# Query and output weights folded into the key and value tables on chip, and the last attention spread over eight steps

## The chip, the cores and the metric

The kernel runs on one core of one Trainium2 chip. The metric is the device time of one execution in microseconds (us). The engines are TensorE (PE; its weight loads are listed as PEld), VectorE (DVE), ScalarE (ACT), GpSimd (POOL) and SyncE (SP), which issues most of the transfers.

## What is computed

The reference is a small network over 128 sequences of 128 tokens, 64 wide, all in float32. Each token's vector is a sum of rows of three hashed n-gram tables; then come a plain attention, a routed feed-forward part, a channel attention with an MLP, and last a product-key memory whose results feed an attention. Each part is added to what goes in. The change concerns the last part:

```python
q = (x @ Wq).reshape(b, n, HEADS, DIM) * DIM ** (-0.5)        # 8 heads, 64 wide
kv_scores, indices = _pk(x, Wq_pk, pk_keys)                   # 16 of 4096 rows a head, softmax over them
k = einsum('bnhk,bnhkd->bnhd', kv_scores, keys_table[ind])
v = einsum('bnhk,bnhkd->bnhd', kv_scores, values_table[ind])
sim = einsum('bihd,bjhd->bhij', q, k)                         # then a causal mask
out = einsum('bhij,bjhd->bhid', softmax(sim), v)
return out.reshape(b, n, HEADS * DIM) @ Wo
```

Keys and values enter linearly, so for each head a table of keys times the head's `Wq` and of values times the head's rows of `Wo` gives the same scores and the same sum over heads.

## The kernel before

The work goes in groups of two sequences (`PAIR`), 64 groups. Each engine has a program of its own, and all of them run `body(i)` for i from -2 to 64, written out at both ends and as a hardware loop (`Fori`) for 1 to 61. A body has 64 steps t; what each engine does in a step is written out by hand, and semaphores tie the engines. In body i four groups are in work at once:

- the front (`front`, `key_sims`) of group i+2, one front step in every second step t: everything before the product-key memory;
- the choice of table rows (`select`) of group i+1 on VectorE, one head in eight steps. Heads 0 to 3 are gathered: VectorE works out row numbers (`row_index`, L921 to L928), GpSimd issues 16 indirect gathers for each of the 8 pairs of a head and a sequence (`head_rows`, L466), ScalarE scales the rows (L674), and TensorE adds them up by transposing them (`weighted_sum`, L1344). A ring of four buffers (`rows`, `RING`) holds the gathered rows. Heads 4 to 7 are dense: their table, 32 tiles of 128 rows a head, lies on chip (`table`, loaded by one transfer at L405), and `codes`, `bars_for`, `dense_pairs` (L1308, L1310), `dense` (L654) and `dense_sum` (L1321) weigh all rows of it, one pair of tiles a step;
- the last attention (`queries`, `scores`, `back`) of group i, 16 blocks b (8 heads, 2 sequences), one in four steps (`BACK_STEPS`).

A block of the last attention goes through these stages, stage s in step 4b + s, in two PSUM banks (`turn_ps`) that alternate:

- 0: TensorE multiplies `x4T_cur` by the head's query weights (L1358), once the addition of block b-2 is made (`y_added`).
- 1: ScalarE copies the queries (`qhT`); TensorE then transposes keys and values (L1372), forms the scores (L1373) and adds the mask (L1374).
- 2: ScalarE copies the value rows (`v_rows`), VectorE takes the negated maximum (L999).
- 3: ScalarE takes the exponential (L700), VectorE the reciprocal of its sum (L1003).
- 4: TensorE transposes the probabilities (L1382), VectorE copies them (`b_probsT`, L1007).
- 5: TensorE multiplies by the values (L1386), VectorE copies the head's output (`headT`, L1011).
- 6: TensorE multiplies by the output weights (L1390), VectorE divides and adds (L1021).

So stages 1 to 6 have hand-overs within one step. In a step TensorE does, in this order: `codes`, `back`, `dense_pairs`, `scores`, `dense_sum`, `queries`, `weighted_sum`, the front. VectorE does `select`, then `back`, then `codes`, then `bars_for` for two steps ahead, which may run ahead of TensorE's `dense_pairs` by about a step. Body -2 has only the front of group 0; body -1 has the front of group 1 and the choice of rows of group 0, with the first dense pair in step 24. TensorE waits for the table's transfer at the start of body -1.

Of the kernel before, what the change touches and what calls it, by code (L numbers as in the profile page):

```python
# [15 lines left out]
PAIR = 2  # L16
# [32 lines left out]
STEPS = 64  # L49
UNIT_STEPS = STEPS // HEADS  # L50
# [58 lines left out]
def tower(nc, x, emb2, emb3, emb4, attn_w, wi_aug, route, wr, br, ws, bs, wo_ffn, bo, qkv_aug, norm_gb,  # L109
          fc1_aug, fc2, bfc2, wq_pk, pk_keys, wq, kv_table, dense_table, wo, const, stage, out):  # L110
    ctx = ExitStack()
    with ctx:
# [11 lines left out]
        piece_dram = nc.dram_tensor("piece_dram", (2, KEYS * PIECES, COLS), BF16).ap()  # L124
        code_dram = nc.dram_tensor("code_dram", (2, KEYS, COLS), BF16).ap()
# [18 lines left out]
        wq_sb = sb("wq_sb", [DIM, HEADS * DIM])  # L144
        wo_sb = sb("wo_sb", [DIM, HEADS, DIM])
# [109 lines left out]
        qhT = [sb(f"qhT{p}", [DIM, TOK]) for p in range(2)]  # L255
# [6 lines left out]
        headT = [sb(f"headT{p}", [DIM, TOK]) for p in range(2)]  # L262
# [16 lines left out]
        const_loaded, stage_loaded, tables_loaded = sem("const_loaded"), sem("stage_loaded"), sem("tables_loaded")  # L279
# [30 lines left out]
        q_ps_ready, qhT_ready, v_ready, v_copied = sem("q_ps_ready"), sem("qhT_ready"), sem("v_ready"), sem("v_copied")  # L310
        b_neg_ready, b_probs_ready = sem("b_neg_ready"), sem("b_probs_ready")
        b_pT_ps_ready, b_pT_ready = sem("b_pT_ps_ready"), sem("b_pT_ready")
        headT_ps_ready, headT_ready = sem("headT_ps_ready"), sem("headT_ready")
# [46 lines left out]

        def tile_count(g, d, k):

            return TILES * (DENSE * g + d) + k + 1

        def iterations(eng, body):
# [5 lines left out]
            for i in (GROUPS - 2, GROUPS - 1, GROUPS):  # L371
# [3 lines left out]
                       (gb_sb, norm_gb), (fc1_sb, fc1_aug), (fc2_sb, fc2), (bfc2_sb, bfc2), (wq_pk_sb, wq_pk),  # L375
                       (wq_sb, wq), (wo_sb, wo)]
# [6 lines left out]
        def _(sp):  # L383
# [15 lines left out]

            sp.wait_ge(experts_ready, 1)  # L400
            sp.dma_start(expert_table.rearrange("(e p) c -> p e c", p=128), experts).then_inc(experts_stored, 16)
            sp.wait_ge(experts_stored, 16)
            sp.wait_ge(hashT_ready, 1)
            sp.wait_ge(consts_set, 1)
            sp.dma_start(table[:, :, :, :].rearrange("p a b d -> p (a b d)"), dense_table).then_inc(tables_loaded, 16)  # L405
# [58 lines left out]
        def _(pool):  # L464
# [17 lines left out]
            def head_rows(g, q):  # L482
# [5 lines left out]
                for k in range(TOP):  # L488
                    gather(rows[:, q % RING, k, :], kv_table, row_index[:, q // PAIR, q % PAIR, k:k + 1]).then_inc(rows_loaded[q % RING], 16)

            def body(i):
                for q in range(SUMS):
# [13 lines left out]
        def _(act):  # L506
# [179 lines left out]
            def back(g, b, stage):  # L686
                n = BACKS * g + b
                p = b % 2
                if stage == 1:
                    act.wait_ge(q_ps_ready, n + 1)  # L690
                    hold(act, g)
# [11 lines left out]
            def body(i):  # L703
                for t in range(STEPS):
# [5 lines left out]
                    if valid(i):  # L710
                        back(i, t // BACK_STEPS, t % BACK_STEPS)
# [761 lines left out]
```

## Time and profile before

| | before |
|---|---|
| median of 3 runs | 13419.29 us (13409.72 to 13426.66) |
| profiled execution | 13413.44 us |
| its span, first to last instruction | 13411.6 us |
| mean granted TensorE clock | 0.898 |
| PE, PEld busy | 11085.9, 7591.7 us |
| DVE busy | 9703.7 us |
| ACT busy | 7347.5 us |
| POOL busy | 8773.5 us |

Busy time leaves out waits, branches, drains and the issuing of transfers. The durations come from the one profiled execution. The span is what is cut into windows; the 1.8 us around it belong to the execution.

### The profile page before, as it was taken

What the parts mean: (1) busy time and instruction counts of PE and PEld (TensorE: products, weight loads), DVE (VectorE), ACT (ScalarE), POOL (GpSimd) and SP (SyncE); (2) the same over time, 40 slices, a digit from 0 to 9 for tenths busy, and PEclk for the clock granted to TensorE, in tenths of its full rate; (3) what the DMA queues carried; (4) which work ended last, traced back from release to release, by engine and by line L of the source; (5) the groups of instructions that cost most, each with busy time, mean ns of one, the idle gap of its engine ahead of it and who ended that gap; (6) DMA issues with size and microseconds to landing.
All of it is one profiled execution on the core that took longest, in us unless ns stands there. A gap on an engine that the chain in (4) does not pass through costs nothing.

```text
span 13411.6 us, 274905 instructions
## 1 busy us (share of the span) xinstructions
PE 11085.9 (83%) x54665; PEld 7591.7 (57%) x55683; DVE 9703.7 (72%) x47162; ACT 7347.5 (55%) x23105; POOL 8773.5 (65%) x8651
## 2 busy tenths in 40 slices
PE   5888888888888888888888888888888888888888
PEld 3555555555555555555555555555555555555555
DVE  5777777777777777777777777777777777777776
ACT  3555555555555555555555555555555555555555
POOL 4766666666666666666666666666676666666666
PEclk8988899899898898988989988889888998889898
DMA  4443434344343443434443444344434443443443
GB/s 113 102 100 98 102 97 102 97 101 100 97 102 97 102 100 100 100 98 100 100 100 100 101 99 103 98 100 101 100 100 100 99 103 98 101 100 100 102 99 89
DMA packets 1313854, 1340.32 MB, mean 100 GB/s; under 512 B 276201, under 2 KB 1139405, under 8 KB 1278989
## 3 DMA queue, kind: packets, MB, share of 16 engines
q1 hardware_dynamic: 1034268, 761.16, 22.4%
q0 software_dynamic: 277744, 558.79, 17.2%
q8 instruction: 646, 10.58, 0.3%
q14 instruction: 1196, 9.79, 0.3%
HBM read 1241.17 MB, written 77.74 MB: 98 GB/s over the span
## 4 chain that ended last, share of the span: by engine, by line
PE 48%; DVE 29%; issue 11%; DVEq 6%; ACT 5%; ACTq 0%; DMA 0%; SPq 0%; POOL 0%
PE dense_ps L1321 16%; PE pair_ps L1310 5%; PE kv_ps L1344 5%; DVE tile_store L985 4%; PE pair_ps L1308 4%; PE turn_ps L1390 3%; PE turn_ps L1373 2%; DVE onehot L925 2%; DVE onehot L922 2%; DVE bars L844 2%; DVE pos L860 2%; DVE rest L862 2%; DVE tile_store L980 2%; PE turn_ps L1386 1%; DVEq L921 1%
## 5 line engine op out<-in xcount | busy, mean ns | idle before, releaser
L466 POOL DMA_INDIRECT rows<-in_kv_table,row_index x8192 | 8324.1, 1016 | 4351.0 <-issue 3081.6
L1321 PE MATMUL dense_ps<-pair_weight,table 128*128 128x256 f32 x16384 | 4806.6, 420 | 0.7 <-ACT pair_weight L654 0.7
L654 ACT ACTIVATE pair_weight<-pair_ps 128x512 f32<-128x512 f32 x4096 | 2441.0, 596 | 2842.4 <-PE pair_ps L1310 2745.4
L1321 PEld LDWEIGHTS dense_ps<-pair_weight,table 128*128 128x128 f32 x16384 | 3113.1, 211 | 364.6 <-ACT pair_weight L654 1.7
L674 ACT ACTIVATE rows<-rows,weight 128x128 f32<-128x128 f32 x8192 | 2806.2, 394 | 15.8 <-DMA rows<-in_kv_table,row_index 6.0
L1310 PE MATMUL pair_ps<-tile_store,sel 96*128 96x256 bf16 x8192 | 1712.5, 293 | 148.3 <-issue 129.9
L844 DVE TENSOR_TENSOR bars<-rankB,countB 128x1024 bf16<-128x1024 bf16 x2048 | 1404.5, 686 | 37.3 <-issue 10.1
L1308 PE MATMUL pair_ps<-bars,barred 128*128 128x512 bf16 x3078 | 1304.2, 424 | 52.1 <-issue 38.2
L1310 PEld LDWEIGHTS pair_ps<-tile_store,sel 96*128 96x128 bf16 x8192 | 858.4, 105 | 657.8 <-issue 192.4
L1344 PE MATMUL kv_ps<-C,rows 128*128 128x128 f32 x8192 | 1176.1, 290 | 0.0
L1344 PEld LDWEIGHTS kv_ps<-C,rows 128*128 128x128 f32 x8192 | 996.9, 149 | 155.1 <-issue 104.2
L1021 DVE SCALAR_TENSOR_TENSOR y_sum<-turn_ps,b_rsum,y_sum 128x64 f32<-128x64 f32 x768 | 214.2, 279 | 1036.1 <-PE turn_ps L1390 1002.5
L1390 PE MATMUL turn_ps<-wo_sb,headT 64*128 64x64 f32 x2048 | 503.1, 331 | 521.4 <-DVE headT L1011 521.4
L508 ACT ACTIVATE kvT<-kv_ps 128x128 f32<-128x128 f32 x512 | 141.9, 277 | 1323.5 <-PE kv_ps L1344 1323.5
L1386 PE MATMUL turn_ps<-b_probsT,v_rows 128*64 128x128 f32 x2048 | 458.0, 307 | 469.4 <-DVE b_probsT L1007 469.3
L1390 PEld LDWEIGHTS turn_ps<-wo_sb,headT 64*128 64x128 f32 x2048 | 354.8, 216 | 860.4 <-issue 827.8
L985 DVE TENSOR_TENSOR tile_store<-tile_store 128x2048 int16<-128x2048 int16 (+3 forms) x1024 | 674.7, 659 | 81.3 <-issue 0.9
L1308 PEld LDWEIGHTS pair_ps<-bars,barred 128*128 128x128 bf16 x4096 | 406.6, 99 | 499.1 <-issue 314.0
L1003 DVE RECIPROCAL b_rsum<-b_sum 128x1 f32<-128x1 f32 x1024 | 162.5, 159 | 643.1 <-ACT b_probs L700 634.0
L1386 PEld LDWEIGHTS turn_ps<-b_probsT,v_rows 128*64 128x64 f32 x2048 | 203.5, 140 | 676.2 <-issue 635.3
L1382 PE MATMUL turn_ps<-C,b_probs 128*128 128x128 f32 x1024 | 311.2, 304 | 286.0 <-issue 137.2
L1373 PE MATMUL turn_ps<-kvT,qhT 64*128 64x128 f32 x2048 | 546.0, 350 | 0.0
(204 smaller groups left out, 16870.3 us busy)
## 6 DMA issues: line engine op xcount, KB each, us to landing
tile_store<-z_dram SPq DMA_DIRECT2D x512, 512.0 KB
tile_store<-piece_dram SPq DMA_DIRECT2D x2048, 96.0 KB
rows<-in_kv_table,row_index POOLq DMA_INDIRECT x8192
rankB<-code_dram SPq DMA_DIRECT2D x2048, 64.0 KB
countB<-code_dram SPq DMA_DIRECT2D x2048, 32.0 KB
piece_dram<-pieces SPq DMA_DIRECT2D x256, 192.0 KB
code_dram<-code SPq DMA_DIRECT2D x256, 64.0 KB
emb<-in_emb,index_cur POOLq DMA_INDIRECT x390
```

The costliest lines, as they stand in the source:

```text
L466: return nc.gpsimd.indirect_dma_start(out=dst, out_offset=None, in_=table, in_offset=bass.IndirectOffsetOnAxis(ap=index, axis=0))
L654: nc.scalar.activation(pair_weight[:, k % 2, :], pair_ps[k % 2][:, :], ACT.Exp).then_inc(pair_weight_ready, 1)
L674: last = nc.scalar.activation(rows[:, q % RING, k, :], rows[:, q % RING, k, :], ACT.Copy, scale=weight[:, h, s, k:k + 1])
L844: v.tensor_tensor(bars[:, k // 2 % 2, :, :], rankB[d % 2][:, jb:jb + 4, :], countB[d % 2][:, k // 4:k // 4 + 1, :].broadcast_to([128, 4, C ...
L985: v.tensor_tensor(distance[d % 2][:, 0:width, :], distance[d % 2][:, 0:width, :], distance[d % 2][:, width:2 * width, :], ALU.min)
L1308: mm(ps[:, :], barred[:, :], bars[:, k // 2 % 2, 2 * (k % 2):2 * (k % 2) + 2, :].rearrange("p a t -> p (a t)"), start=True, stop=False)
L1310: last = mm(ps[:, COLS * jh:COLS * (jh + 1)], sel[:, jh, :], tiles[d % 2][:, k, :], start=False, stop=(jh == 1))
L1321: last = mm(dense_ps[:, 0:COLS], table[:, d, 2 * k + jh, :], pair_weight[:, k % 2, COLS * jh:COLS * (jh + 1)], start=(k == 0 and jh == 0), ...
L1344: last = mm(sum_ps, rows[:, q % RING, k, :], ident, start=(k == 0), stop=(k == TOP - 1), is_transpose=True)
L1373: mm(score_ps[p], qhT[p][:, :], kvT[0:DIM, h, s, :], start=True, stop=False)
L1386: mm(turn_ps[p][0:DIM, 256:384], v_rows[p][:, :], b_probsT[p][:, :], start=True, stop=True).then_inc(headT_ps_ready, 1)
L1390: mm(y_ps[p], headT[p][:, :], wo_sb[:, BACK_HEADS[b // PAIR], :], start=True, stop=True).then_inc(y_ps_ready, 1)
```

## The change

Query and output weights are no longer applied to tokens. In body -2 ("the fold pass") TensorE multiplies every tile of 128 table rows by a 128x128 matrix that holds the head's `Wq` (scaled) and `Wo` on its diagonal (`fold`, laid in the memory of `kvT`). The table is now passed in transposed (`tables_t`); SP loads it in 16 chunks of 16 tiles into the ring `rows`. ScalarE copies each bank of four folded tiles: those of heads 0 to 3 go to two buffers (`folded`, in the memory of `tile_store`), from which SP stores them to a DRAM table `folded_dram` that the gathers then read; those of heads 4 to 7 go to `table` directly. GpSimd waits for the stores at the head of body -1, TensorE for the last copy. The one transfer of the dense table is gone, and so are the loads of `wq` and `wo` as they were.

In the last attention the query product, its copy, the head product and its copy are gone. The scores come from `x4T_cur` and the folded keys directly, at the end of stage 0; the last product multiplies the probabilities by the folded values. The order is now: 0 transpose and scores (TensorE), 1 `v_rows` copy (ScalarE), 2 maximum (VectorE), 3 exponential (ScalarE), 4 transpose (TensorE), 5 `b_probsT` copy (ScalarE, no longer VectorE) and reciprocal (VectorE), 6 last product (TensorE), 7 a drain and the addition (VectorE). The scores of block b still wait for the addition of block b-2.

```diff
+CHUNK = 16
+CHUNKS = HEADS * SLOTS // CHUNK
+BANK_TILES = 4
...
+        def back_at(i, t, lag):
+            t -= lag
+            g = i + t // STEPS
+            t %= STEPS
+            return g, t // BACK_STEPS, t % BACK_STEPS + lag
... SP
+            sp.wait_ge(fold_cleared, 1)
+            sp.dma_start(fold[0:DIM, :, 0:DIM], wq_t).then_inc(fold_loaded, 16)
+            sp.dma_start(fold[DIM:128, :, DIM:2 * DIM], wo).then_inc(fold_loaded, 16)
+            for c in range(RING):
+                load_chunk(c)
             sp.wait_ge(experts_ready, 1)
             sp.dma_start(expert_table.rearrange("(e p) c -> p e c", p=128), experts).then_inc(experts_stored, 16)
-            sp.dma_start(table[:, :, :, :].rearrange("p a b d -> p (a b d)"), dense_table).then_inc(tables_loaded, 16)
+            for c in range(CHUNKS):
+                if c + RING < CHUNKS:
+                    sp.wait_ge(fold_ps_ready, (c + 1) * CHUNK // BANK_TILES)
+                    load_chunk(c + RING)
+                if c < CHUNKS // 2:
+                    sp.wait_ge(fold_copied, (c + 1) * CHUNK // BANK_TILES)
+                    sp.dma_start(folded_dram[c * CHUNK * 128:(c + 1) * CHUNK * 128, :].rearrange("(k p) d -> p k d", p=128),
+                                 folded[c % 2]).then_inc(fold_stored[c % 2], 16)
... GpSimd
-                    gather(rows[:, q % RING, k, :], kv_table, row_index[...])
+                    gather(rows[:, q % RING, k, :], folded_dram, row_index[...])
... ScalarE
-                if stage == 1:
-                    act.wait_ge(q_ps_ready, n + 1)
-                    copy(qhT[p][:, :], turn_ps[p][0:DIM, 384:512]).then_inc(qhT_ready, 1)
-                elif stage == 2:
+                if stage == 1:
                     act.wait_ge(v_ready, n + 1)
                     copy(v_rows[p][:, :], turn_ps[p][:, DIM:2 * DIM]).then_inc(v_copied, 1)
+                elif stage == 5:
+                    act.wait_ge(b_pT_ps_ready, n + 1)
+                    copy(b_probsT[p][:, :], turn_ps[p][:, 128:256]).then_inc(b_pT_ready, 1)
+            def fold_copy(t):
+                act.wait_ge(fold_ps_ready, t + 1)
+                ...
+                copy(dst, pair_ps[t % 2][:, :].rearrange("p (k d) -> p k d", k=BANK_TILES)).then_inc(fold_copied, 1)
... VectorE
-                elif stage == 3:
+                elif stage == 5:
                     v.reciprocal(b_rsum[p][:, :], b_sum[p][:, :])
-                elif stage == 4:
-                    v.tensor_copy(b_probsT[p][:, :], turn_ps[p][:, 128:256]).then_inc(b_pT_ready, 1)
-                elif stage == 5:
-                    v.tensor_copy(headT[p][:, :], turn_ps[p][0:DIM, 256:384]).then_inc(headT_ready, 1)
-                elif stage == 6:
+                elif stage == 7:
+                    dve.drain()
... TensorE, scores
                 if some(n - 1):
                     pe.wait_ge(y_added, n - 1)
-                mm(turn_ps[b % 2][0:DIM, 384:512], wq_sb[:, h * DIM:(h + 1) * DIM], x4T_cur[...]).then_inc(q_ps_ready, 1)
-                mm(score_ps[p], qhT[p][:, :], kvT[0:DIM, h, s, :], start=True, stop=False)
+                mm(score_ps[p], x4T_cur[:, TOK * s:TOK * (s + 1)], kvT[0:DIM, h, s, :], start=True, stop=False)
... TensorE, back
-                elif stage == 5:
+                elif stage == 6:
                     pe.wait_ge(b_pT_ready, n + 1)
-                    mm(turn_ps[p][0:DIM, 256:384], v_rows[p][:, :], b_probsT[p][:, :]).then_inc(headT_ps_ready, 1)
-                elif stage == 6:
-                    mm(y_ps[p], headT[p][:, :], wo_sb[:, BACK_HEADS[b // PAIR], :]).then_inc(y_ps_ready, 1)
+                    mm(y_ps[p], b_probsT[p][:, :], v_rows[p][:, :]).then_inc(y_ps_ready, 1)
+            def fold_tiles(t):
+                if t >= 2:
+                    pe.wait_ge(fold_copied, t - 1)
+                pe.wait_ge(chunk_loaded[c % RING], 16 * (c // RING + 1))
+                for k in range(BANK_TILES):
+                    tile = t * BANK_TILES + k
+                    last = mm(pair_ps[t % 2][:, 128 * k:128 * (k + 1)], chunks[c % RING][:, tile % CHUNK, :], fold[:, tile // SLOTS, :])
+                last.then_inc(fold_ps_ready, 1)
```

## Rows read from the trace of the kernel before

**Rows 1.** The page, busy us (share of the span) and instructions of each engine.
```profile
PE 11085.9 (83%) x54665; PEld 7591.7 (57%) x55683; DVE 9703.7 (72%) x47162; ACT 7347.5 (55%) x23105; POOL 8773.5 (65%) x8651
```

**Rows 2.** Busy time by stretch of eight steps, one round, from the span's start.
```profile
core 0: us, PE busy (x) PEld busy (x) DVE busy (x) ACT busy (x) POOL busy (x), PEclk, DMA share, GB/s
6301.50:6332.40 30.90, 24.02 (x112) 15.66 (x113) 16.30 (x98) 14.62 (x46) 23.66 (x24) 0.83 0.27 68
6332.40:6358.70 26.30, 20.68 (x100) 13.94 (x101) 23.28 (x97) 13.17 (x46) 7.55 (x8) 0.87 0.44 113
...
sum 208.30, PE 173.69 PEld 118.66 DVE 151.26 ACT 114.65 POOL 136.55; mean PE 21.71 PEld 14.83 DVE 18.91 ACT 14.33 POOL 17.07
```

**Rows 3.** The start: timeline, one window, one transfer (count, us to landing).
```profile
65.32 0.17 DVE L772 COPY index_cur<-index_all 128x8 int32<-128x8 int32 x1 [31.99 <-DMA expert_w<-expert_table,index_cur]
...
130.05 0.60 DVE L857 MAX8 top<-sims 128x8 f32<-128x64 f32 x4 [5.24 <-ACT sims L508]
...
60.00:130.00 70.00, 35.88 (x102) 22.48 (x102) 14.14 (x70) 16.06 (x42) 6.61 (x7) 1.00 0.07 23
...
table<-in_dense_table SPq DMA_DIRECT2D x1, 22.5
...
6004.11 0.73 PEld L1321 LDWEIGHTS dense_ps<-pair_weight,table 128*128 128x128 f32 x4
```

**Rows 4.** The chain of waits around 6402: start us, us, what.
```profile
6401.67 0.99 DVE onehot L925
...
6404.06 0.40 PE turn_ps L1390 x2
```

**Rows 5.** Waits of the same round: who for whom, us, times, longest.
```profile
DVE y_sum L1021 <- PE turn_ps L1390: 22.9, 7, 5.5
...
PE turn_ps L1386 <- DVE b_probsT L1007: 8.1, 4, 5.0
PE turn_ps L1390 <- DVE headT L1011: 7.8, 3, 3.2
...
PE turn_ps L1372 <- ACT qhT L508: 4.1, 4, 2.8
PE kv_ps L1287 <- ACT kvT L508: 3.8, 4, 1.0
```

**Rows 6.** GpSimd: all row gathers (busy us, mean ns, idle before), one loop start.
```profile
L466 POOL DMA_INDIRECT rows<-in_kv_table,row_index x8192 | 8324.1, 1016 | 4351.0 <-issue 3081.6 <-DVE row_index L928 1269.1 <-PE kv_ps L1344 0.3
...
6404.82 0.99 POOL L466 DMA_INDIRECT rows<-in_kv_table,row_index  x1 [10.24 <-issue]
```

**Rows 7.** Groups of the last attention and one drained group, whole span.
```profile
L1358 PE MATMUL turn_ps<-x4T_cur,wq_sb 64*64 64x128 f32 x2048 | 449.7, 300 | 0.0
L1386 PE MATMUL turn_ps<-b_probsT,v_rows 128*64 128x128 f32 x2048 | 458.0, 307 | 469.4 <-DVE b_probsT L1007 469.3
L1390 PE MATMUL turn_ps<-wo_sb,headT 64*128 64x64 f32 x2048 | 503.1, 331 | 521.4 <-DVE headT L1011 521.4
...
L1007 DVE COPY b_probsT<-turn_ps 128x128 f32<-128x128 f32 x1024 | 286.3, 280 | 8.1 <-PE turn_ps L1382 8.1
L1011 DVE COPY headT<-turn_ps 64x128 f32<-64x128 f32 x1024 | 277.7, 271 | 240.6 <-PE turn_ps L1386 239.9
...
L895 DVE MAX8 best<-pairs 128x8 f32<-128x50 f32 x1024 | 166.6, 204 | 46.7 <-issue 0.2
```

**Rows 8.** Clock: one window, and two pieces of the chain.
```profile
6308.00:6318.00 10.00, 9.76 (x33) 6.10 (x34) 6.60 (x43) 4.28 (x13) 7.82 (x8) 0.59 0.20 52
...
6310.60 1.81 PE dense_ps L1321 x4
...
6415.94 0.92 PE dense_ps L1321 x4
```

More of the change, by code:

```diff
@@ L261, in tower @@
         b_probsT = [sb(f"b_probsT{p}", [TOK, TOK]) for p in range(2)]
-        headT = [sb(f"headT{p}", [DIM, TOK]) for p in range(2)]
+        fold = kvT[:, :, 0, :]
+        chunks = [rows[:, r, :, :] for r in range(RING)]
+        folded = [b[:, :, :].rearrange("p a t -> p (a t)").bitcast(F32).rearrange("p (c d) -> p c d", c=CHUNK) for b in tile_store]
         y_sum = sb("y_sum", [TOK, PAIR, DIM])
@@ L488, in head_rows @@
                 for k in range(TOP):
-                    gather(rows[:, q % RING, k, :], kv_table, row_index[:, q // PAIR, q % PAIR, k:k + 1]).then_inc(rows_loaded[q % RING], 16)
+                    gather(rows[:, q % RING, k, :], folded_dram, row_index[:, q // PAIR, q % PAIR, k:k + 1]).then_inc(rows_loaded[q % RING], 16)
             def body(i):
+                if isinstance(i, int) and i == -1:
+                    for p in range(2):
+                        pool.wait_ge(fold_stored[p], 16 * CHUNKS // 4)
+                    pool.wait_ge(fold_ps_ready, CHUNKS * CHUNK // BANK_TILES)
                 for q in range(SUMS):
@@ L709, in body @@
                             codes(i + 1, d, stage)
-                    if valid(i):
-                        back(i, t // BACK_STEPS, t % BACK_STEPS)
+                    if isinstance(i, int) and i == -2:
+                        fold_copy(t)
+                    for lag in (4, 0):
+                        g, b, stage = back_at(i, t, lag)
+                        if valid(g):
+                            back(g, b, stage)
                     g, d, k = dense_at(i, t)
@@ L1036, in _ @@
             v.memset(keys_sb[:], 0.0).then_inc(keys_cleared, 1)
+            v.memset(kvT[:], 0.0).then_inc(fold_cleared, 1)
             v.memset(ones_row[:, :], 1.0)
@@ L1407, in body @@
                         codes(i + 1, t // 16, t % 16)
[L1408 to L1413 removed]
+                    if isinstance(i, int) and i == -2:
+                        fold_tiles(t)
+                    for lag in (4, 0):
+                        g, b, stage = back_at(i, t, lag)
+                        if valid(g):
+                            back(g, b, stage)
                     g, d, k = dense_at(i, t)
@@ L1416, in body @@
                         dense_pairs(g, d, k)
-                    if stage == 1 and valid(i):
-                        scores(i, b)
                     g, d, k = dense_at(i, t - 1)
@@ L1421, in body @@
                         dense_sum(g, d, k)
-                    if stage == 0 and valid(i):
-                        queries(i, b)
+                    if t % BACK_STEPS == 0 and valid(i):
+                        scores(i, t // BACK_STEPS)
                     g, q, r = scale_at(i, t - UNIT_STEPS)
```

95 lines of the change are left out of this document (47 added, 48 removed).

## The prediction

> **What bounds the kernel now.** I began with the busy shares of the page [rows 1]. No engine is full: TensorE 83%, VectorE 72%, ScalarE 55%. So the question is who waits for whom, and where. One round of the main loop (64 steps, one pair of sequences) cut into eight stretches of eight steps [rows 2] (the first two of the eight and their sum stand there) shows two kinds that alternate. In the first of the two TensorE is the fuller (24.02 of 30.90 us, VectorE 16.30), in the second VectorE (23.28 of 26.30, TensorE 20.68). Over the four of the first kind TensorE is busy 84.8 us of 99.6, over the four of the second VectorE 95.0 of 108.7. The round is 208.3 us; I use 207.5 as the mean over the run, an estimate of mine: the span less the 130 us of the start [rows 3], over 64.
>
> The chain of waits goes the same way [rows 4]: it runs through VectorE in the index search (L925), crosses to TensorE at L1390, and stays on TensorE until the next search. The waits of the same round [rows 5] say how tightly the two are tied. VectorE waits 22.9 us for the last product of the attention (L1390); with that for ScalarE's exponential, its loop's end and small ones it is some 40 us, so that it is really occupied about 168 us of the 208 (its 151 busy plus drains and issue). TensorE waits 8.1 us for `b_probsT`, 7.8 for `headT`, 4.1 for `qhT`, all of them copies between matmuls of the last attention, and 3.8 for the `kvT` copy that frees a bank. Each of these hand-overs falls within a step or between neighbouring ones, so the engine that is ahead is held every step.
>
> GpSimd has a floor of its own. 8192 + 390 + 65 gathers of 1.016 us [rows 6], each followed by 0.30 us of issue (3081.6 less 64 x 10.24, over 8128), and once a round 10.24 us in place of it at the loop's start: a round has 135 gathers, 135 x 1.316 + 9.9 = 187.6 us. It now waits 1269 us in all for row numbers, 20 a round [rows 6], which fits 207.5 less 187.6.
>
> **The change, part by part.**
> *TensorE work.* Gone are the query product (L1358, 449.7 us) and the head product (L1386, 458.0) [rows 7]; the last product now multiplies probabilities by 64 folded value columns, and I price it like L1390 (331 ns a pass, two passes). So 908 us go, 14.2 a round, 7 of them in the four stretches where TensorE is the fuller.
> *VectorE.* The copies `b_probsT` (286.3) and `headT` (277.7) go [rows 7]: 564 us, 8.8 a round, 4.9 with their gaps in the four stretches where VectorE is the fuller. A drain is added before each of 1024 additions. A drain of this kernel costs some 46 ns as idle time (46.7 us before the 1024 MAX8 of L895 [rows 7]), so 0.7 us a round, on the path only in VectorE's stretches: 0.4.
> *ScalarE.* It loses the `qhT` copy of 64x128 and takes the `b_probsT` copy of 128x128, which cost VectorE about the same as its own 64x128 one (280 and 271 ns [rows 7]): nothing. With 55% busy it also covers that the copy waits at its head of queue for TensorE's transpose of the step before; behind it stand the `pair_weight` exponentials, which TensorE needs a step later. Without that cover it would cost up to the 2.8 us of a wait a few times a round.
> *Hand-overs.* Scores, `v_rows`, maximum, exponential, transpose, copy, product and addition now lie one step apart or two. The 20 us of TensorE waits [rows 5] lose their cause. What takes their place: scores of block b wait for the addition of block b-2, which is now in the step just before instead of two before. Behind that wait stand TensorE's weighted sums and front products, and for those ScalarE waits. So the two engines may still differ by about a step, and no more.
> *Sum for a round.* Limits today: VectorE's stretches 95.0 x 168/151.3 = 105.5; TensorE's 84.8 + 5.2 of gaps that stay (the `kvT` wait and issue) = 90.0; together 195.5 against 208.3, so 12.8 us are lost to the coupling. Limits after: 105.5 - 4.9 + 0.4 = 101.0 and 90.0 - 7.0 = 83.0, together 184.0. Of the 12.8 I keep three quarters, 9, since the one-step tie stays and the front's in-step hand-overs (L763 to L1145) are not touched: 193.0 a round. That is above GpSimd's 187.6, so that floor is not reached, but nearly. Gain 207.5 - 193.0 = 14.5, times 64 = 928 us. The bounds: all coupling loss gone is 184, held at 187.6 by GpSimd, a gain of 19.9 x 64 = 1274; nothing but the removed work, each engine's in its own stretches (908 x 99.6/208.3 = 434 and 564 x 108.7/208.3 = 294), is 728.
>
> *The fold pass.* Body -2 today runs only the first front, from 65.3 to about 130 us [rows 3]. It now also has 64 fold tiles of four f32 products, 8 weight loads and 8 passes. TensorE's nearest: the 128x128 f32 loads of L1321, 0.73 us for four, so 1.46 a tile, 93 us for 64. Two tiles and the front's own share (35.9 us of matmul over 27 front steps [rows 3], 1.3) make 4.2 us per two steps: 27 x 4.2 + 10 x 1.46 = 129 against today's 65, plus 10 or so of hand-overs that aren't covered. ScalarE's copies of the banks, one a step, hide in the 45% that it is idle [rows 1]. The chunk transfers hide as well: 8.4 MB of table took 22.5 us [rows 3], so 16 loads of 1.05 MB are about 45 us and the 8 stores, in 512 B rows, some more, of 130. The first front waited 32 us for an expert gather that ran beside that transfer and started at 65.3 [rows 3]; I take 9 us off that, and 3 on for the fold weights that VectorE waits for ahead of the hashes. Net +70. Lower bound: the tiles fill TensorE's idle half first, 93 - 34 - 6 = +50. Upper: nothing overlaps, 93 - 6, and a third of the tiles runs at the slow rate of [rows 8], +120. GpSimd's wait for the stores is at the head of body -1, where it would wait for row numbers for 13 steps anyway; SP's code transfers stand behind its stores, and these end with chunk 7, half a body early.
>
> Sum: 13413.4 (the profiled execution; its span is 13411.6, the median of the runs 13419.3, 6 us more) - 928 + 70 = 12555.
>
> **The clock, and what the skill says.** Four dense passes take 0.92 us on the chain at full rate, and 1.81 in a stretch with granted clock 0.59 that follows a wait of TensorE for `b_probsT`, 5.0 us the longest [rows 5, 8]: mostly 1.2 GHz instead of 2.4. Over the run the clock is 0.898. The Trainium skill (TensorE: Matmul & The Clock Gate, HAM oscillation) says that idle gaps bring the slow rate back, and by it a TensorE with less to do could lose part of what it saves; the trace agrees that slow stretches follow waits. It is the last rival below, priced from rows.
> The trace has TensorE busy 83% and its loads 57% [rows 1]. The Trainium skill (Perfetto Trace Analysis, Identifying the Most-Contended Engine) takes loads, not matmuls, as the measure for TensorE; by it VectorE and GpSimd are nearer their limit than TensorE, and the gain would be the small one.
>
> **Rivals.**
> *GpSimd's floor* (0.17): the coupling loss vanishes and gathers bind, 187.6 a round: 13413 - 1274 + 70 = 12209, from 12150 to 12400. For it: 187.6 stands close under 193. Against: the tie of one step.
> *Only the work goes* (0.19): the waits move to `y_added` and to the exponential, 728 + 0: 13413 - 728 + 70 = 12755; between 12700 and 12970. For it: VectorE's stretches don't change their order.
> *Hardly a gain* (0.09): VectorE's chain binds in all stretches, and only its 564 us x 108.7/208.3 less the drains, or less still, come back: 13413 - 270 + 70 = 13210, from 12970 to 13390.
> *Slower* (0.04): the clock. If TensorE's own stretches ran at the slow rate, their 77.7 us would grow towards twice that. It decides when they lose what the round gains, 14.5 less 70/64, or 13.4 us: when a sixth more of them is slow. At a third more the round is 219 us and the time 13413 + 730 + 70, 14200. Against: three of the waits that come before slow stretches go.
> *My forecast* (0.50): 12400 to 12700. The rest (0.01) is no change: within 0.2%, 27 us, which is about what a measurement of this kernel can tell from none. That the fold doesn't do its work is excluded by the code: both products are gone from the loop.
>
> The range 12150 to 12970 leaves out about 1 in 7 above and next to nothing below. Faster 0.95, same 0.01, slower 0.04.
>
> **What would show it.** Right: no L1358 and L1386 products; TensorE busy near 10200 us plus the fold; waits for VectorE's copies gone and a new, smaller one before the scores; the round by GpSimd's loop starts near 193; GpSimd waits for row numbers down to 5 us a round; body -1 starting some 70 us later than at 130 [rows 3]. Wrong: if the round is 187.6 with GpSimd never waiting, the floor was the story; if scores wait for L1021 over 10 us a round, the one-step tie was dearer; if the clock's mean is under 0.85, the clock.

## The result and the profile after

The changed kernel takes 12257.86 us (median of 3 runs, 12240.76 to 12260.88) against 13419.29: ratio 0.913, 95% interval 0.911 to 0.915. The profiled execution took 12260.88 us with a span of 12259.0. It is faster, and the time lies inside the range; but it is 297 us below the forecast of 12555, outside the forecast's own 12400 to 12700, and in the band of the rival "GpSimd's floor" (12209 worked out). So the question for the experiments was whether that rival's mechanism is the cause. It is not.

The busy line of the page of the changed kernel, to be read beside [rows 1]:
```profile
PE 9865.3 (80%) x52099; PEld 7158.7 (58%) x52099; DVE 9259.5 (76%) x45115; ACT 7308.5 (60%) x23169; POOL 9081.4 (74%) x8651
```
No engine is full by its busy time here either. VectorE shows 444 us less, TensorE 1221 less with the fold in it (the page of before lacks 1018 of its matmuls, 54665 against 55683 loads, so the two PE sums compare only roughly); GpSimd shows 308 more for the same gathers. The mean granted clock is 0.906 after 0.898.

One round of the changed kernel by stretch of eight steps, first two stretches and sum (compare [rows 2]; sum 208.30 there):
```profile
core 0: us, PE busy (x) PEld busy (x) DVE busy (x) ACT busy (x) POOL busy (x), PEclk, DMA share, GB/s
6339.10:6368.50 29.40, 22.12 (x105) 14.88 (x105) 17.57 (x114) 14.43 (x46) 22.39 (x24) 0.84 0.33 83
6368.50:6392.50 24.00, 16.14 (x94) 11.79 (x93) 20.52 (x75) 13.52 (x46) 18.59 (x17) 0.94 0.62 149
...
sum 188.00, PE 150.78 PEld 109.23 DVE 144.71 ACT 113.58 POOL 141.01; mean PE 18.85 PEld 13.65 DVE 18.09 ACT 14.20 POOL 17.63
```
The mean round, taken from one copy of `x4T_next` to the next over the loop, went from 207.5 to 188.7 us.

Where the 1152.6 us between the two spans went can be summed exactly from the first and the last maximum of the similarities. VectorE's MAX8 on `sims`, kernel before (count, duration ns min/median/max, first to last start in us):
```profile
L857 DVE MAX8 top<-sims x2048: 193/208/229, 130.1 to 13282.2; 128x8 f32<-128x64 f32 x187
```
The same instruction of the changed kernel:
```profile
L910 DVE MAX8 top<-sims x2048: 193/209/229, 152.8 to 12136.7; 128x8 f32<-128x64 f32 x187
```
The start is 22.7 us longer (152.8 against 130.1 [rows 3]), the rounds 13152.1 - 11983.9 = 1168.2 shorter, the tail 129.4 - 122.3 = 7.1 shorter.

Waits of the changed kernel over the whole span (engine, line, what it waited for: us in total, times, longest):
```profile
POOL rows L494 <- issue: 2767.7, 8171, 5.1
PEld turn_ps L1420 <- issue: 1222.9, 607, 6.4
ACT pair_weight L686 <- PE pair_ps L1355: 1107.2, 1424, 3.1
PE turn_ps L1420 <- ACT b_probs L728: 1016.6, 375, 6.1
ACT b_probs L728 <- DVE b_neg L1052: 923.3, 260, 4.8
...
DVE b_neg L1052 <- ACT v_rows L540: 523.7, 261, 11.0
...
DVE y_sum L1067 <- PE turn_ps L1424: 386.4, 254, 3.2
...
POOL rows L494 <- DVE row_index L981: 138.0, 21, 75.4
```
GpSimd's wait for row numbers went from 1269 us [rows 6] to 138, of which 75 stand before the first gather. This view misses a part of it. The gather of [rows 6] with 10.24 us of idle time, put down to `issue` there and called a loop start, is not at the loop's start: it is the first gather of the third pair, 32 gathers behind the branch. VectorE's last operation on that pair's row numbers ends at 6403.73, and the gather starts at 6404.82:
```profile
6402.74 0.99 DVE L928 TENSOR_REDUCE row_index<-onehot 128x16 int32<-128x800 f32 x1
```
Over the rounds 5 to 59 this distance is 1.09 us in every one, and 1.07 in the changed kernel, however long the idle time was. So it is a wait for VectorE. The view of who waited for the row numbers counts it (us, times), in the kernel before and in the changed one:
```profile
  POOL rows L466: 1833.8, 170
```
```profile
  POOL rows L494: 359.2, 80
```
Without the first gather's wait that is some 28 us a round before and 4.4 now.

VectorE's wait for the last product, 22.9 us in the round of [rows 5] and 1324.1 in the whole run before, is 386 us now, 6 a round. The largest wait of TensorE is now the transpose's for the exponential, and its cause is one line lower: the exponential waits for VectorE's maximum.

The groups of the last attention and GpSimd's gathers (busy us, mean ns | idle before), to be read beside [rows 6, 7]:
```profile
L494 POOL DMA_INDIRECT rows<-folded_dram,row_index x8192 | 8619.4, 1052 | 2905.7 <-issue 2767.7 <-DVE row_index L981 138.0
...
L1411 PE MATMUL turn_ps<-kvT,x4T_cur 64*128 64x128 f32 x2048 | 565.9, 361 | 0.0
L1424 PE MATMUL turn_ps<-v_rows,b_probsT 128*128 128x64 f32 x2048 | 388.5, 274 | 314.6 <-ACT b_probsT L540 309.2 <-issue 4.8
...
L1410 PE MATMUL turn_ps<-C,kvT 128*128 128x128 f32 x1024 | 320.1, 313 | 15.2 <-DVE y_sum L1067 10.4 <-issue 4.4 <-DVE out_sb L1067 0.4
...
L540 ACT ACTIVATE b_probsT<-turn_ps 128x128 f32<-128x128 f32 x1024 | 273.1, 267 | 5.8 <-PE turn_ps L1420 5.1
```
The query and the head product are gone. L1410, the transpose that opens `scores`, is what waits for the addition: the one-step tie, for which the forecast kept a large part of the coupling loss, shows as 10.8 us of idle time in the whole run.

### The profile page after: what moved, and what is told of

It reads as the page before. It is cut to its first block, busy times and chain, and to the rows that moved or that the text cites. A ratio compares the mean times of both kernels' runs of the same rounds, so it can differ in the third digit from the quotient of the medians.

```text
span 12259.0 us, 263925 instructions
## 1 busy us (share of the span) xinstructions
PE 9865.3 (80%) x52099; PEld 7158.7 (58%) x52099; DVE 9259.5 (76%) x45115; ACT 7308.5 (60%) x23169; POOL 9081.4 (74%) x8651
## 4 chain that ended last, share of the span: by engine, by line
DVE 35%; PE 34%; issue 14%; DVEq 8%; POOL 4%; ACT 3%; DMA 2%; ACTq 0%; SPq 0%; POOLq 0%
PE dense_ps L1366 12%; DVE tile_store L1038 5%; DVE onehot L975 4%; DVE onehot L978 4%; PE pair_ps L1353 4%; PE kv_ps L1389 4%; POOL rows L494 3%; PE pair_ps L1355 3%; DVE tile_store L1033 3%; DVE bars L897 2%; DVE pairs L941 2%; PE turn_ps L1411 2%; DVEq L974 2%; DMA tile_store<-z_dram 1%; DVE pos L924 1%
## 5 line engine op out<-in xcount | busy, mean ns | idle before, releaser
L494 POOL DMA_INDIRECT rows<-folded_dram,row_index x8192 | 8619.4, 1052 | 2905.7 <-issue 2767.7
L1366 PE MATMUL dense_ps<-pair_weight,table 128*128 128x256 f32 x16384 | 4665.8, 411 | 2.0 <-ACT pair_weight L686 2.0
L1353 PE MATMUL pair_ps<-bars,barred 128*128 128x512 bf16 x4096 | 1699.3, 415 | 332.6 <-DVE bars L897 292.6
L728 ACT ACTIVATE b_probs<-turn_ps,b_neg 128x128 f32<-128x128 f32 x1024 | 372.5, 364 | 923.4 <-DVE b_neg L1052 923.3
L1420 PEld LDWEIGHTS turn_ps<-C,b_probs 128*128 128x128 f32 x1024 | 155.3, 152 | 1285.3 <-issue 1222.9
L1353 PEld LDWEIGHTS pair_ps<-bars,barred 128*128 128x128 bf16 x4096 | 445.2, 109 | 569.0 <-issue 435.4
L1038 DVE TENSOR_TENSOR tile_store<-tile_store 128x2048 int16<-128x2048 int16 (+3 forms) x1024 | 674.7, 659 | 77.7 <-issue 0.4
L1052 DVE TENSOR_REDUCE b_neg<-turn_ps 128x1 f32<-128x128 f32 x1024 | 290.3, 283 | 525.9 <-ACT v_rows L540 523.7
L1424 PE MATMUL turn_ps<-v_rows,b_probsT 128*128 128x64 f32 x2048 | 388.5, 274 | 314.6 <-ACT b_probsT L540 309.2
L1424 PEld LDWEIGHTS turn_ps<-v_rows,b_probsT 128*128 128x128 f32 x2048 | 363.3, 205 | 431.7 <-issue 371.9
L1411 PE MATMUL turn_ps<-kvT,x4T_cur 64*128 64x128 f32 x2048 | 565.9, 361 | 0.0
L494 POOL DMA_INDIRECT emb<-in_emb,index_cur x390 | 400.2, 1026 | 207.5 <-issue 118.3
L975 DVE TENSOR_TENSOR onehot<-best_pos,C 128x800 f32<-128x800 uint32 x512 | 509.7, 995 | 44.0
```

Of the source, the lines that this page charges most:

```text
L494: return nc.gpsimd.indirect_dma_start(out=dst, out_offset=None, in_=table, in_offset=bass.IndirectOffsetOnAxis(ap=index, axis=0))
L975: v.tensor_tensor(onehot[:, :, :], best_pos[:, s, :].unsqueeze(2).broadcast_to(shape), iota.unsqueeze(1).broadcast_to(shape), ALU.is_equal)
L1038: v.tensor_tensor(distance[d % 2][:, 0:width, :], distance[d % 2][:, 0:width, :], distance[d % 2][:, width:2 * width, :], ALU.min)
L1353: mm(ps[:, :], barred[:, :], bars[:, k // 2 % 2, 2 * (k % 2):2 * (k % 2) + 2, :].rearrange("p a t -> p (a t)"), start=True, stop=False)
L1366: last = mm(dense_ps[:, 0:COLS], table[:, d, 2 * k + jh, :], pair_weight[:, k % 2, COLS * jh:COLS * (jh + 1)], start=(k == 0 and jh == 0), ...
L1411: mm(score_ps[p], x4T_cur[:, TOK * s:TOK * (s + 1)], kvT[0:DIM, h, s, :], start=True, stop=False)
```

## The experiments

Each kernel is the changed one with the edit shown; small edits that only follow from it are left out. Times are medians; each ratio is to runs of the kernel before on the same chip (13426 to 13431 us there), with its 95% interval. The changed kernel was not run beside them: it has 0.913 [0.911, 0.915] against runs of 13419 us, so a difference to its 12258 us of under some 40 us tells nothing by itself.

**Is it GpSimd?** `g14`:
```diff
-                for k in range(TOP):
+                for k in range(TOP - 2):
                     gather(rows[:, q % RING, k, :], folded_dram, ...)
```


> The changed kernel with 14 instead of 16 row gathers for each of the eight pairs of a round (the last two rows of each buffer keep old data; leaves out an eighth of the gathered sum's terms). 16 gathers of about 1.35 us less a round, 21.6 us. Theory 'GpSimd is the bound' (it waits only 1 us of 188.7 a round): the time falls until the coupling of TensorE and VectorE stops it; if that lies at the 184 us of the prediction's limits, 64 x 4.7 = 300 us less, about 11960; it could fall more, at most 21.6 x 64 = 1380. Rival 'TensorE and VectorE bind, GpSimd only happens to be full': no change, 12258 within 25 us.

Measured 12201.6 us (12181 to 12228), 0.909 [0.907, 0.910]: 56 us less, for some 21 us less work of GpSimd in each round. The mean round is 188.5 against 188.7. Of the 58 us between the two profiled executions 34 lie between the first and the last maximum of `sims`, the others at the start and the end. Its waits on GpSimd:
```profile
POOL rows L494 <- issue: 2129.1, 6981, 0.3
POOL rows L494 <- DVE row_index L981: 1932.9, 187, 73.0
```
GpSimd now idles 30 us a round, and the round moves by 0.2 us. The floor's number agreed with the result, its mechanism did not.

**How much is folding, how much spacing?** `tight` keeps the fold and puts the hand-overs as near as they were:
```diff
@@ VectorE
+                elif stage == 4:
+                    dve.wait_ge(b_pT_ps_ready, n + 1)
+                    v.tensor_copy(b_probsT[p][:, :], turn_ps[p][:, 128:256]).then_inc(b_pT_ready, 1)
-                elif stage == 7:
+                elif stage == 5:
@@ TensorE, last product
-                elif stage == 6:
+                elif stage == 5:
```


> Folding alone: both products and the head copy are gone, but the hand-overs stand as close as before (scores in stage 1, values copied and maximum in 2, exponential and reciprocal in 3, transpose and VectorE's copy in 4, product and addition in 5). By the prediction's terms only the removed work comes back, 728 us less the start's 23: 12710, without VectorE's second copy some 130 more, 12850. Theory 'the one-step hand-overs gave the larger part': at or above 12700. Rival 'the removed work gave nearly all': under 12450.

Measured 12889.1 us (12887 to 12899), 0.960 [0.958, 0.962]; mean round 198.8. Folding with the old distances gives 540 us, the distances with the copy moved to ScalarE another 631. By `dve_copy` below about 120 of these belong to the copy's engine; the rest, some 510, goes with the distances, the place of `scores` in its step and the drain, which were not taken apart. Two of its waits:
```profile
PE turn_ps L1419 <- ACT b_probs L728: 1012.5, 385, 6.1
...
PE turn_ps L1423 <- DVE b_probsT L1056: 826.3, 389, 7.3
```
The second is 309.2 in the changed kernel. The first is as long there, so the distances neither made nor removed it.

`pe_work` has the distances and puts both removed products back, into places that nobody reads:
```diff
+                mm(turn_ps[p][0:DIM, 384:512], attn_w_sb[0:DIM, 0, :], x4T_cur[:, TOK * s:TOK * (s + 1)], start=True, stop=True)
                 nc.tensor.transpose(turn_ps[p][:, 0:2 * DIM], kvT[:, h, s, :], ident)
@@
+                    mm(turn_ps[p][0:DIM, 256:384], v_rows[p][:, :], b_probsT[p][:, :], start=True, stop=True)
                     mm(y_ps[p], b_probsT[p][:, :], v_rows[p][:, :], start=True, stop=True).then_inc(y_ps_ready, 1)
```


> The changed kernel with its new spacing and the removed TensorE work put back: a 64x64 product of x4T_cur with some weights before each block's scores, and the product of values and probabilities before the last one; nobody waits for either. 908 us of matmul. Theory 'only TensorE's own stretches pay', the prediction's rule: about half, 7 us a round, 450 us more, 12700. Rival 'TensorE has 35 us of waits a round that take it in': under 12350. Rival 'it is on the path everywhere': 900 more, 13150.

Measured 12723.3 us (12712 to 12725), 0.948 [0.946, 0.949]: +465 us. Its busy line:
```profile
PE 10787.8 (85%) x56195; PEld 7449.1 (59%) x56195; DVE 9260.2 (73%) x45115; ACT 7346.1 (58%) x23169; POOL 8892.3 (70%) x8651
```
TensorE has 922 us more to do and half of it, 465, reaches the time. The forecast's sum had 434 of 908.

`dve_copy` gives the copy of the probabilities back to VectorE, at its new distance:
```diff
@@ ScalarE
-                elif stage == 5:
-                    act.wait_ge(b_pT_ps_ready, n + 1)
-                    copy(b_probsT[p][:, :], turn_ps[p][:, 128:256]).then_inc(b_pT_ready, 1)
@@ VectorE, stage 5
+                    dve.wait_ge(b_pT_ps_ready, n + 1)
+                    v.tensor_copy(b_probsT[p][:, :], turn_ps[p][:, 128:256]).then_inc(b_pT_ready, 1)
```


> The changed kernel with the copy of the transposed probabilities on VectorE in stage 5 instead of ScalarE. 286 us more on VectorE, about as much less on ScalarE. Theory 'VectorE's own stretches pay': half, 2.3 us a round, 150 us more, 12410; with the copy behind the choice of rows in its step, and a step between it and the product, up to 250. Rival 'VectorE has slack': within 25 us of 12258.

Measured 12376.5 us (12353 to 12387), 0.921 [0.920, 0.923]: +119 us for a copy that took 286 in [rows 7]. It is VectorE that has to be spared, not ScalarE.

**The fold pass.** `nofold` gathers from the table as passed in and loads the old 8.4 MB table; it leaves `Wq` and `Wo` out of the computation:
```diff
-                    gather(rows[:, q % RING, k, :], folded_dram, row_index[...])
+                    gather(rows[:, q % RING, k, :], kv_table, row_index[...])
-                    if isinstance(i, int) and i == -2:
-                        fold_tiles(t)
```


> The changed kernel without the fold pass: the dense table comes by one transfer and the gathers read the table as passed in, as in the kernel before; weights are left out of the computation altogether. The start by the traces is 23 us shorter before than after (first row gather at 159.1 and 182.1). Theory 'the fold costs only its place in body -2': 23 to 30 us less, 12230. Rival 'my price of 70 was right and something else gained': 70 us less, 12190. Rival 'gathers from the folded table are dearer' (mean 1052 against 1016 ns): 135 x 36 ns x 64 = 310 us less, 11950, with the mean back at 1016.

Measured 12230.5 us, 0.911 [0.909, 0.912]: 27 us less, which the times alone can't tell from none. The traces can: the first maximum of `sims` stands at 131.1 us here and at 152.8 in the changed kernel, so the pass costs some 22 us. Gathers from the old table take 1042 ns here, near the 1052 of the changed kernel and not the 1016 of [rows 6], so most of the longer time does not come from the folded table.

**Can the wait for the exponential be ordered away?** Three orders were tried. `max_first` takes VectorE's maximum ahead of the search in its step:
```diff
+                    g, b, stage = back_at(i, t, 0)
+                    if stage == 2 and valid(g):
+                        back(g, b, stage)
                     if valid(i + 1):
                         select(i + 1, u, j)
```


> The changed kernel with VectorE's maximum (stage 2) ahead of the choice of rows in its step instead of behind it. TensorE waits 1017 us for the exponential before its transpose, and ScalarE 923 for the maximum before that. Theory 'this wait is the tie that binds in VectorE's stretches': several us a round come back, 3 to 5, 12258 - 250 = about 12000. Rival 'GpSimd's 187.7 us a round hold it': no more than 1 us a round, 12200 or above. Rival 'TensorE only waits elsewhere then (scores for the addition, pairs for the bars)': within 25 us of 12258.

Measured 12397.2 us (12387 to 12403), 0.923 [0.922, 0.925]: 139 us slower. Its waits:
```profile
ACT pair_weight L686 <- PE pair_ps L1357: 1886.0, 1601, 4.0
PEld pair_ps L1355 <- issue: 1063.3, 958, 3.2
PE pair_ps L1355 <- DVE bars L897: 871.8, 535, 3.2
```
`late_transpose` moves the transpose a step on:
```diff
-                if stage == 4:
+                if stage == 5:
                     pe.wait_ge(b_probs_ready, n + 1)
```


> The changed kernel with TensorE's transpose of the probabilities in stage 5 instead of 4, so two steps behind the exponential; ScalarE's copy then follows in the same step. Theory 'the wait for the exponential binds': TensorE may run a step further ahead, 2 to 4 us a round less, 12000 to 12130. Rival 'the copy in the same step costs ScalarE and TensorE as much': within 50 us of 12258 or above.

Measured 12361.5 us (12358 to 12367), 0.921 [0.919, 0.922]: 104 us slower. Its waits:
```profile
PEld pair_ps L1353 <- issue: 1360.9, 535, 6.4
PE pair_ps L1353 <- DVE bars L897: 1242.7, 482, 6.1
```
In both the wait for the exponential, 1017 us before, has left the top of the list, and the wait for VectorE's `bars` stands there instead (293 us in the changed kernel, L1353). `bars_first` then favours `bars`:
```diff
+                    g, d, k = dense_at(i, t + 2)
+                    if k % 2 == 0 and valid(g):
+                        bars_for(g, d, k)
                     for lag in (4, 0):
                         g, b, stage = back_at(i, t, lag)
```


> The changed kernel with VectorE's comparison (bars, 0.69 us, every other step) ahead of the maximum and the addition of the last attention in its step, not behind them. The maximum waits 0.51 us on average for the copy of the values, and the comparison stands behind that wait. If the waits of TensorE for the comparison (292.6 us in all) and VectorE's idle time ahead of the maximum (525.9 us) both cost, they are filled here: some 3 us a round less by the two-fifths rule, so that the round comes to GpSimd's list at 187.7, about 12200 us. Rival: the maximum comes 0.2 to 0.7 us later, the wait of TensorE for the exponential grows from 1017 us by as much as the one for the comparison falls or by more, and the time is the same or up to 100 us longer, as in the two orders tried before.

Measured 12302.1 us (12284 to 12310), 0.916 [0.915, 0.918]: 44 us more, barely above the 40 that tell nothing, and the wait is back at the exponential:
```profile
PEld turn_ps L1420 <- issue: 1571.5, 634, 8.8
PE turn_ps L1420 <- ACT b_probs L728: 1366.6, 360, 8.4
ACT b_probs L728 <- DVE b_neg L1052: 1171.9, 263, 6.9
```
The wait changes its name with the order, and the engine behind it is VectorE each time.

**Less for VectorE, where it counts.** `dve_less` halves the three operations per row number, so that it looks through 25 of 50 pairs and gets 0 for the others:
```diff
-                    shape = [TOK, TOP, PAIRS]
+                    shape = [TOK, TOP, PAIRS // 2]
```


> The changed kernel with the three operations behind each row number (comparison, product and sum over 16 x 50, of 0.99 us each, 24 in a round) cut to 16 x 25. The numbers of the rows gathered are then wrong where the wanted pair lies in the half left out (0 instead); nothing else is left out. VectorE has some 11.6 us a round less to do, GpSimd its 16 gathers a pair as before. If the two limits merely coincide (work of TensorE and VectorE gives 188.7 us a round, GpSimd's list about 187.7), GpSimd must now catch the round: at least 187.7 us, 12195 us or more in all, with GpSimd not waiting. If GpSimd's list is no limit at all, the rule found so far (two fifths of VectorE's work counts) gives 188.7 - 0.41 x 11.6 = 183.9 us, some 11950 us. If VectorE's work counts only where it lies ahead of the maximum, nothing changes either, but then GpSimd must show waits.

`dve_less_g14` is that kernel with 14 gathers.

> The kernel of dve_less (the three row-number operations cut to half their length) with 14 gathers in place of 16 for each pair, the last two rows of each sum left as they were; the sum over them is wrong for it. GpSimd's list is then about 166 us a round. If GpSimd's list was what held dve_less at 187.7 us a round, this one goes to 183.9 us by the two-fifths rule, some 11950 us less the 50 us that fewer gathers gave outside the rounds; if GpSimd's list plays no part, it is the same as dve_less but for those 50 us.

Measured 11765.5 us (11764 to 11774), 0.876 [0.875, 0.878], and 11492.1 us (11484 to 11502), 0.856 [0.855, 0.858]. Both readings of the expectations fell: the first kernel is far under the "floor" of 187.7 us a round, at 180.6, and the second at 177.2, below the two-fifths rule (183.9), which takes two fifths of VectorE's work to count. GpSimd's waits, `dve_less`:
```profile
POOL rows L494 <- issue: 2496.9, 8191, 0.3
POOL emb L494 <- issue: 118.2, 388, 0.3
POOL rows L494 <- DVE row_index L981: 74.4, 1, 74.4
```
and `dve_less_g14`:
```profile
POOL rows L494 <- issue: 2151.6, 7044, 0.7
POOL rows L494 <- DVE row_index L981: 1295.7, 124, 70.9
```
In `dve_less` GpSimd waits once in the whole run, before its first gather, and no gather of rows after it stands behind more than 0.3 us. The 4 us or so at the third pair, a wait for row numbers, are gone too, since these now come early. Here GpSimd is the bound, at 180.6 us, and taking gathers away gives 3.4 us a round more. VectorE's work is 10.2 us a round smaller, and with GpSimd out of the way the round falls by 11.5, all of it and not two fifths.

**The loop's branch.** `hint_pool` gives GpSimd's loop a hint for the branch back, `hint_all` all loops:
```diff
-            with eng.Fori(1, GROUPS - 2) as i:
+            with nc.Fori(1, GROUPS - 2, engines=OrderedEngineSet([eng.engine]), hint_back_edge=hinted) as i:
```


> The changed kernel with the loop's back edge prefetched on GpSimd alone (a branch hint; same work, same order). GpSimd's first two gathers of a round start 3.5 to 5 and 1.5 us late now. Theory 'GpSimd is the bound': up to 4.7 us a round less, 64 x 4 = 250 us less, 12000, or less where the other engines' limit comes first. Rival 'TensorE and VectorE bind': 12258 within 25 us.

> The changed kernel with the hint for the branch back of the loop on all engines (it was on GpSimd alone before, without effect). VectorE and TensorE stand 3.3 and 2.3 us longer than usual at the start of each of 62 iterations. If the hint works for them, at most 62 x 3.3 = 200 us less; if it does nothing, as on GpSimd, within 0.2% of the changed kernel.

Measured 12241.8 us (12236 to 12261), 0.912 [0.910, 0.913]: no difference to tell. The late gathers that its expectation counted on are the waits for row numbers shown above, and no hint for GpSimd's branch could shorten them. `hint_all`: 12137.5 us (12107 to 12163), 0.9045 [0.903, 0.906]: 1% under the changed kernel. VectorE's first copy of a round in the changed kernel, with the idle time before it:
```profile
L825 DVE COPY index_cur<-index_all 128x8 int32 (+1 forms) x64 | 12.8, 199 | 230.7 <-issue 211.4 <-DMA expert_w<-expert_table,index_cur 19.3
```
and in `hint_all`:
```profile
L826 DVE COPY index_cur<-index_all 128x8 int32 (+1 forms) x64 | 11.0, 171 | 69.4 <-issue 50.0 <-DMA expert_w<-expert_table,index_cur 19.5
```
61 idle stretches of 3.47 us became 0.82, 2.65 us a round, and the mean round is 2.56 shorter (186.2). How much of it is VectorE's was not isolated: with the hint on all loops ScalarE's idle time put down to `issue` before `pair_weight` fell too, from 122.7 us in the run to 9.1. That is the fastest kernel here that computes everything.

## Why two fifths, a half, or all of it

The maxima of `sims` mark each head's eight steps on VectorE, so the mean length of each of the eight stretches can be taken over 62 rounds. Four of them hold the row search (`onehot`, L975 to L981), four don't. Sums of the means in us a round, and beside them how many of TensorE's passes (weight loads, whose records are complete) fall in each kind:

| kernel | without search: us, passes | with search: us, passes | round |
|---|---|---|---|
| before | 95.5, 435 | 112.0, 435 | 207.5 |
| tight | 91.1, 397 | 107.8, 409 | 198.8 |
| changed | 76.5, 344 | 112.2, 462 | 188.7 |
| pe_work | 83.4, 374 | 112.7, 495 | 196.1 |
| dve_copy | 76.3 | 114.6 | 190.9 |
| g14 | 76.3 | 112.1 | 188.5 |
| dve_less | 77.2 | 103.4 | 180.6 |
| dve_less_g14 | 74.9 | 102.3 | 177.2 |
| hint_all | 75.9 | 110.2 | 186.1 |

Work given to TensorE lengthens the first column (pe_work +6.9 for 8.0 us more of matmul in it, and in the second +0.5 for 6.4), work given to or taken from VectorE mostly the second (dve_copy -0.2 and +2.4; dve_less_g14 -1.6 and -9.9). So a unit of work counts by the stretch in which it lies, and an average like "two fifths" belongs only to work that is spread evenly. The halved operations all lie in the second kind and counted in full.

And the distances: from tight to the changed kernel 53 of TensorE's 806 passes a round move from the first kind of stretch to the second. Three stretches (without, with, without search) of one round of `tight`; the number behind PEld is the one to follow:
```profile
6504.90:6528.50 23.60, 21.18 (x98) 15.25 (x98) 12.90 (x85) 13.81 (x44) 17.95 (x19) 0.78 0.32 70
6528.50:6554.40 25.90, 21.02 (x101) 15.42 (x104) 23.29 (x97) 13.47 (x44) 13.20 (x12) 0.87 0.49 123
6554.40:6574.90 20.50, 18.52 (x107) 13.11 (x109) 13.46 (x88) 13.70 (x47) 15.53 (x16) 1.00 0.37 82
```
the same three of the changed kernel:
```profile
6203.60:6220.30 16.70, 15.76 (x83) 11.68 (x82) 12.65 (x83) 10.76 (x36) 12.73 (x14) 0.85 0.32 77
6220.30:6248.10 27.80, 21.38 (x120) 15.46 (x119) 23.52 (x96) 17.07 (x56) 18.28 (x18) 0.97 0.49 126
6248.10:6269.50 21.40, 20.31 (x102) 14.61 (x101) 13.15 (x86) 12.43 (x43) 16.28 (x17) 0.80 0.29 76
```
98, 104 and 109 loads become 82, 119 and 101. TensorE does a part of its work beside VectorE's search, where it had idled, and has less left for the stretches in which it is the one waited for. That is what the wider hand-overs buy: 14.6 us a round less in the first kind; 4.4 come back in the second. The granted clock does not explain it: over the stretches without search it is 0.84 in both kernels. That the moved passes are the cause is read from these counts and from `pe_work`; no run moved passes alone. One stretch with search of `dve_less_g14`, to be set beside 27.80 us with 23.52 of VectorE:
```profile
5823.30:5848.40 25.10, 21.03 (x120) 15.55 (x122) 20.74 (x95) 17.01 (x56) 16.20 (x15) 1.00 0.51 127
```
2.78 us less of VectorE, 2.70 less of the stretch.

## Why the prediction came out as it did

The time lies in the stated range only because that range takes in the band of a rival, and that rival's number met the result by chance.

- *What bounds the kernel* held: stretches of two kinds that alternate, TensorE and VectorE. So did the rule for removed TensorE work, half of it (434 worked out, 465 by `pe_work`).
- *Coupling kept: 9 of 12.8 us a round. This is the step that failed.* By the forecast's own measure, span less start over 64, the round came to 189.2 ((12259.0 - 152.8) / 64), not 193.0: by its limit of 184.0 about 5 were kept, and this term makes some 247 us of the 297. Of the two reasons given for keeping it, the tie of the scores to the addition costs 10.8 us in the run. The other, the front's hand-overs, is real: TensorE's wait for `xn` was 210.5 us and is 329.2. What the forecast lacked is that the distances let TensorE's work change its stretch, 53 passes a round.
- *The limits by kind, 101.0 and 83.0: near in sum, wrong in place.* Its edges were others than those of the table, but it wanted 4.5 us less in VectorE's stretches and has 0.2 more, and 7.0 less for the products in TensorE's, which lost 19.0. `tight` has the 4 us less in VectorE's (107.8); the distances gave them back. The longer wait for the exponential (126 us in all before, 1017 after) is no sign of that, as `tight` has it too (1012.5).
- *The fold pass, +70: too dear.* The start is 22.7 us longer, and 21.7 longer than that of `nofold`; even the lower bound, +50, was too high. From 80 to 130 us TensorE is busy 43.97 of 50 us, and 29.23 in the kernel before; the tiles went into time in which it had been idle (35.88 busy of 70 in [rows 3]) to a larger part than the lower bound took.
- *The sum*: -1168.2 in the rounds for -928, +22.7 for +70, -7.1 at the end for 0. Together these are the 294 us between the profiled execution and 12555.
- *GpSimd's floor at 187.6: wrong as a number and as a bound.* It took the 10.24 us of [rows 6] for a fixed cost of GpSimd in each round, and they are a wait for VectorE's row numbers. GpSimd so waited some 28 us a round before and not 20, and the forecast's own figures give a list of 135 x 1.316 = 177.7 us, under its limit of 184.0. In `dve_less`, where no gather but the first waits, the list takes 180.6. At 188.7 the changed kernel only looked near a limit: GpSimd still waited 4.4 us a round, and with 14 gathers (`g14`) the round moved by 0.2. The forecast's test for this rival, "187.6 with GpSimd never waiting", would nearly have called it shown by the 138 us of the first view.
- *Only the work goes*: near what folding without distances does (12889), and refuted for the change itself.
- *Products removed, and TensorE busy near 10200 plus the fold*: 922 us for the products (908 forecast), but the page shows 9865.3 with the fold in it. Products that stayed show less too: dense sums 4665.8 us (4806.6 before), and the last product 274 ns a pass, not the 331 of L1390 [rows 7].
- *The clock*: 0.898 to 0.906, so the rival built on it did not come. The Trainium skill (TensorE: Matmul & The Clock Gate, HAM oscillation) says that idle gaps between groups of matmuls bring the slow rate back; here the mean did not fall, though TensorE's waits for ScalarE and VectorE grew from about 1970 to about 2310 us.
- The Trainium skill (Perfetto Trace Analysis, Identifying the Most-Contended Engine) judges TensorE's headroom by its weight loads, 57% in the kernel before, and by that the gain was to be the small one. `pe_work`, half of 922 us, speaks against it here: in two of its own stretches the matmuls fill 94 and 95% (15.76 of 16.70, 20.31 of 21.40 us), the loads 70 and 68; over all stretches without search it is 87% and 63%.

## What to carry to other kernels

Cut the loop into its kinds of stretches before pricing an edit, with edges that one engine's program sets, and give each unit of work the price of the stretch in which it lies; wider hand-overs then win by letting the engine that is slower in one kind do its work during the other. A wait on top of the list that moves to another line with each order tried is no fault of the order but an engine that has too much to do there. An engine with hardly a wait left is not thereby the bound: take work from it, and see whether the time moves. And before idle time is booked as a fixed cost, set the instruction behind it beside the end of what it reads: if the distance is the same in every round while the idle time is not, it is a wait.

## What the runs showed of the hardware

- At the branch back of its loop VectorE stood 3.47 us in the changed kernel, and 0.82 with the hint. GpSimd shows no such stall: in `dve_less` no gather of rows behind the first waits more than 0.3 us. The Trainium skill (Runtime: NRT & Kernel Launch, Instruction fetch mechanics) says that a taken branch to code outside the fetched pages stalls the engine; VectorE's rows fit that, and no run here shows the fetch itself.
- A gather of GpSimd starts 1.07 to 1.09 us behind the end of the VectorE operation that releases it at the third pair, 0.94 to 0.98 at the first.
- A gather's time depends on what runs beside it: 1016 ns before, 1052 after, 1042 in `nofold`, 1020 in `dve_less`. The median is 0.944 to 0.947 us; over 1.15 us take 1227 of 8192 before, 1549 in the changed kernel, 1126 in `dve_less`. In the changed kernel the long ones are 27% of all gather time, but hold 93, 68 and 85% of the time in which a gather runs beside VectorE's L1033, L1038 and L975. That VectorE's work is the cause was not isolated.
